# Zero products ahead of transposes and in the prologue, and new instruction orders on every engine, in a cross-attention and expert kernel

## The diff under test

`keep_busy(n)` is new: a product of zeros of 512 columns into the transposes' bank, behind the wait that the transpose of unit n would have; thirteen calls stand ahead of `scores`, `turn` and others. More products of zeros (`fill`) stand around `project_k` in the prologue. The orders of TensorE, ScalarE, VectorE and GpSimd are written out anew. The first `hidden` steps wait for their own bank's `shift`, where one wait for all 16 units stood. GpSimd clears `k_heads[2]`, and two head copies go from GpSimd to VectorE. Semaphores are split to suit, and helpers are cut in parts (`head_roots` in a first and a last one, for instance). The core of the diff:

```diff
+            clear_values(0)
+            clear_values(1)
+            place_ones()
+            clear_heads(2)
             lambda_products()
-            for w in range(2):
-                weights_low(w)
             lambdas()
             out_weights()
+            squared_differences(0)
+            squared_differences(1)
+            scale_heads(0)
+            weights_low(0)
+            weights_low(1)
             selectors_low()
             weights_low(2)
             weights_low(3)
-            for i in range(TC):
-                squared_differences(i)
-            scale_heads(0)
-            for w in range(VP):
-                weights_low(KP + w)
-            squared_differences(TC)
-            for n in range(NF):
-                if not vector_low(n) and not full(n):
-                    low_hidden(n)
+            weights_low(4)
+            squared_differences(2)
+            weights_low(5)
+            weights_low(6)
+            weights_low(7)
+            low_hidden(0)
+            low_hidden(1)
+            low_hidden(2)
+            low_hidden(3)
+            low_hidden(4)
+            low_hidden(5)
+            low_hidden(6)
+            low_hidden(7)
+            low_hidden(8)
+            low_hidden(10)
+            low_hidden(12)
 
...
+            def keep_busy(n):
+                if n >= 2:
+                    pe.wait_ge(exped, n - 1)
+                else:
+                    pe.wait_ge(k_lo_ok, n + 1)
+                zero_product(pt_ps[n % 2])
 
...
             def hidden(n):
-                if n >= NF:
-                    return
                 c, s = divmod(n, FS)
+                if n < 3:
+                    pe.wait_ge(shifted, NU - RING + n + 1)
                 if n == 0:
-
-                    pe.wait_ge(shifted, NU)
                     pe.wait_ge(fn_lo_ok, 1)
                     pe.wait_ge(ew_lo_ok, KP)
                 if s == 0 and c:
...
                     pe.wait_ge(spread_in_s, 16)
+                    pe.wait_ge(shifted, NU)
+                if n == 1:
                     pe.wait_ge(exped, NU - 1)
...
+            def set_bits(r):
+                if r == 0:
+                    pe.wait_ge(zeros_ok, 1)
                 zero_product(bank[r]).then_inc(bits_set, 1)
-            for r in range(3):
+
+            def fill(n):
                 zero_product(bank[6])
+
+            set_bits(0)
+            set_bits(1)
+            set_bits(2)
+            set_bits(3)
+            fill(1)
             project_k(0)
+            fill(2)
+            fill(3)
+            fill(4)
+            fill(5)
             project_k(1)
-            zero_product(bank[7])
+            fill(8)
+            fill(11)
             turn_x(0)
+            turn_x(1)
             project_q(0)
-            turn_x(1)
             project_q(1)
+            keep_busy(0)
             scores((0,))
+            project_v(0)
             scores((1,))
-            project_v(0)
+            project_k(2)
             turn(0)
             scores((2, 3))
+            project_v(1)
             turn(1)
+            scores((4, 5))
             attend(0)
-            project_k(2)
             attend(1)
+            keep_busy(2)
             turn(2)
-            scores((4, 5))
-            turn(3)
-            attend(2)
-            project_v(1)
-            attend(3)
             turn_x(2)
             scores((6, 7))
+            turn(3)
+            project_q(2)
+            attend(2)
+            attend(3)
+            keep_busy(5)
             turn(4)
             turn(5)
-            project_q(2)
+            scores((8, 9))
             attend(4)
             attend(5)
-            scores((8, 9))
             turn(6)
             turn(7)
+            scores((10, 11))
             attend(6)
             attend(7)
-            scores((10, 11))
+            keep_busy(8)
             turn(8)
+            scores((12, 13))
+            keep_busy(9)
+            attend(8)
             turn(9)
-            attend(8)
+            keep_busy(10)
+            keep_busy(10)
+            scores((14, 15))
+            turn(10)
             attend(9)
-            scores((12, 13))
-            turn(10)
+            keep_busy(11)
             turn(11)
             attend(10)
+            turn_heads(0)
+            project_out(0)
             attend(11)
-            turn_heads(0)
-            scores((14, 15))
+            keep_busy(12)
             turn(12)
-            project_out(0)
+            keep_busy(13)
             turn(13)
             attend(12)
+            keep_busy(15)
+            keep_busy(14)
+            turn_norm(0)
             attend(13)
+            keep_busy(14)
             turn(14)
+            logits(0)
             turn(15)
-            turn_norm(0)
+            attend(14)
+            attend(15)
             hidden(0)
-            attend(14)
-            logits(0)
-            attend(15)
             hidden(1)
             hidden(2)
+            hidden(3)
             turn_gates(0)
+            hidden(4)
+            hidden(5)
             spread_gate(0)
-            hidden(3)
             spread_gate(1)
             turn_heads(1)
-            down(0)
-            hidden(4)
             spread_gate(2)
             project_out(1)
+            spread_gate(3)
+            spread_gate(4)
+            hidden(6)
+            hidden(7)
+            down(0)
             down(1)
-            hidden(5)
-            spread_gate(3)
             down(2)
-            hidden(6)
-            spread_gate(4)
+            spread_gate(5)
             turn_norm(1)
             down(3)
+            spread_gate(6)
+            spread_gate(7)
             logits(1)
-            hidden(7)
-            spread_gate(5)
             hidden(8)
+            hidden(9)
+            hidden(10)
+            hidden(11)
             down(4)
-            spread_gate(6)
             turn_gates(1)
-            hidden(9)
             down(5)
-            spread_gate(7)
-            hidden(10)
-            for n in range(FS, NF):
-                spread_gate(n)
-                down(n - 2)
-                hidden(n + 3)
-            for n in range(NF - 2, NF):
-                down(n)
+            spread_gate(8)
+            hidden(12)
+            spread_gate(9)
+            down(6)
+            spread_gate(10)
+            down(7)
+            spread_gate(11)
+            hidden(13)
+            hidden(14)
+            spread_gate(12)
+            spread_gate(13)
+            down(8)
+            hidden(15)
+            down(9)
+            down(10)
+            down(11)
+            spread_gate(14)
+            spread_gate(15)
+            down(12)
+            down(13)
+            down(14)
+            down(15)
...
-            copy_mask((14, 15))
+            heads_out(0)
+            sums_out(2)
             weights_high(4)
+            exponents(12)
+            exponents(13)
             weights_high(5)
-            heads_out(0)
-            exponents(12)
-            sums_out(2)
-            exponents(13)
+            norm_out(0)
+            exponents(14)
+            logits_out(0)
+            exponents(15)
+            sums_out(3)
+            relu(0)
+            relu(1)
+            relu(2)
+            relu(3)
             weights_high(6)
+            gates_out(0)
             weights_high(7)
-            exponents(14)
-            exponents(15)
-            norm_out(0)
-            relu(0)
-            logits_out(0)
-            sums_out(3)
-            relu(1)
-            gates_out(0)
-            for n in range(NF):
-                if n + AHEAD < NF:
-                    relu(n + AHEAD)
-                if n == 1:
-                    heads_out(1)
-                if n == 4:
-                    norm_out(1)
-                if n == 5:
-                    logits_out(1)
-                if n == 6:
-                    gates_out(1)
-                if not full(n):
-                    high_hidden(n)
+            heads_out(1)
+            high_hidden(0)
+            relu(4)
+            high_hidden(1)
+            relu(5)
+            high_hidden(2)
+            high_hidden(3)
+            relu(6)
+            norm_out(1)
+            high_hidden(4)
+            high_hidden(5)
+            logits_out(1)
+            relu(7)
+            relu(8)
+            relu(9)
+            high_hidden(6)
+            high_hidden(7)
+            gates_out(1)
+            relu(10)
+            relu(11)
+            relu(12)
+            high_hidden(8)
+            high_hidden(9)
+            relu(13)
+            high_hidden(10)
+            relu(14)
+            high_hidden(11)
+            high_hidden(12)
+            high_hidden(13)
+            relu(15)
...
+            clear_heads(1)
+            clear_zeros()
             x_stats(0)
+            one_head_high(2)
+            x_roots_first(0)
+            k_low(0)
+            x_roots_last(0)
             norm_x(0)
-            k_low(0)
-            dve.wait_ge(consts_in, 16)
...
```

(234 more changed lines are left out.)

49 lines of the change are left out of this document (23 added, 26 removed).

## The computation

```python
# B=64, S=64, D=128; H=16 heads, DH=8; 32 experts of 64, top 4
x = x + attention(layernorm(x), ctx, ctx, mask)   # two softmaxes per head, s1 and s2:
#   attn = softmax(s1) - lam * softmax(s2); out = attn @ v
#   out = out / sqrt(mean(out**2) + eps) * rms_scale * (1 - LAMBDA_INIT); return out @ W_o
def ffn(x, expert_sel, keys, values):             # x is layernorm(x)
    gates = sigmoid(einsum('nd,ed->ne', x, expert_sel))
    sel_val, sel_idx = top_k(gates, 4)            # gate_full: the 4 kept, else 0
    scores = relu(einsum('nd,edf->nef', x, keys)) * gate_full[:, :, None]
    return einsum('nef,efv->nv', scores, values)
x = x + ffn(layernorm(x), ...)
```

## Where the time went without the edit

| what | value |
|---|---|
| median of 3 runs | 121.65 us (121.5 to 121.91) |
| profiled execution | 121.5 us, slowest core's span 119.7 us |
| spans of the 8 cores | 109.4 to 119.7 us |
| busy on the slowest core (core 4) | PE 94.8, PEld 69.9, DVE 64.3, ACT 49.8, POOL 33.0 us |
| mean granted TensorE clock, core 4 | 0.815 (core 7, the fastest: 0.828) |
| chain that ended last, by engine | PE 55%, DVE 19%, ACT 7%, POOL 6%, issue 6%, DMA 4% |

### Its profile

The page is one execution under the profiler, slowest core; times in us unless marked ns, Lnnn a source line. Parts: engine busy times, 40 slices in busy tenths (PEclk is TensorE's granted clock), DMA queues, the critical chain, the costliest instruction groups (busy, mean ns, idle before and its releaser), DMA issues.

```text
span 119.7 us, 2351 instructions; the slowest of 8 cores (109.4 to 119.7 us)
## 1 busy us (share of the span) xinstructions
PE 94.8 (79%) x924; PEld 69.9 (58%) x924; DVE 64.3 (54%) x165; ACT 49.8 (42%) x97; POOL 33.0 (28%) x50
## 2 busy tenths in 40 slices
PE   6495999999997999990396087987796586999981
PEld 2164777778785788880285065832664455677770
DVE  5585498327043913502839931687069674456741
ACT  4018535315336286573025032243245264657600
POOL 6041000000002036496533450001615243623300
PEclk9999999999999655555558655555599999999999
DMA  2850050013889980000000000000000000001001
GB/s 45 247 190 0 33 174 18 0 44 62 170 79 289 384 308 22 0 5 0 0 0 0 0 0 0 5 0 0 0 0 0 0 5 0 0 5 49 0 0 44
DMA packets 3067, 6.53 MB, mean 55 GB/s; under 512 B 560, under 2 KB 1712, under 8 KB 2800
## 3 DMA queue, kind: packets, MB, share of 16 engines
q1 hardware_dynamic: 2768, 5.92, 17.4%
q10 hardware_dynamic: 288, 0.46, 1.5%
HBM read 5.72 MB, written 0.26 MB: 50 GB/s over the span
## 4 chain that ended last, share of the span: by engine, by line
PE 55%; DVE 19%; ACT 7%; POOL 6%; issue 6%; DMA 4%; DVEq 0%; ACTq 0%
PE bank L442 10%; PE bank L564 8%; PE sc L428 7%; PE sc L523 7%; PE bank L458 5%; DMA first_sb<-in_first 4%; PE bank L382 3%; PE bank L394 3%; PE bank L404 2%; DVE shifted_sb L946 2%; ACT sc L689 2%; POOL ew_lo L264 2%; DVE ghid L1075 2%; PE bank L538 2%; PE bank L560 2%
## 5 line engine op out<-in xcount | busy, mean ns | idle before, releaser
L270 POOL TENSOR_TENSOR gh_lo<-ghid,gh_hi 128x512 f16<-128x512 f32 x11 | 12.7, 1154 | 28.1 <-ACT gh_hi L778 28.0
L442 PE MATMUL bank<-consts_sb,shifted_sb 128*128 128x128 f32 x64 | 16.4, 428 | 4.5 <-DVE shifted_sb L946 4.5
L728 ACT ACTIVATE p_f<-bank 128x512 f32<-128x512 f32 x16 | 9.6, 598 | 21.7 <-PE bank L442 21.7
L442 PEld LDWEIGHTS bank<-consts_sb,shifted_sb 128*128 128x128 f32 x64 | 12.3, 222 | 7.5 <-DVE shifted_sb L946 5.9
L458 PEld LDWEIGHTS bank<-v_f,p_f 128*64 128x64 f32 x256 | 13.3, 202 | 4.6 <-issue 3.1
L458 PE MATMUL bank<-v_f,p_f 128*64 128x18 f32 x256 | 14.4, 258 | 1.1 <-ACT os_all L732 0.9
L937 DVE TENSOR_REDUCE rowmax<-sc 128x16 f32<-128x1024 f32 (+1 forms) x9 | 9.9, 1096 | 7.0 <-PE sc L428 6.8
L772 ACT ACTIVATE hid<-sc 128x512 f32<-128x512 f32 x16 | 9.5, 595 | 8.1 <-PE sc L523 8.0
L564 PE MATMUL bank<-ew_hi,gh_hi 128*128 128x128 f16 x56 | 10.7, 226 | 2.7 <-POOL gh_lo L270 2.1
L778 ACT CAST gh_hi<-ghid 128x512 f16<-128x512 f32 x14 | 8.7, 620 | 7.8 <-DVE ghid L1075 7.8
L264 POOL TENSOR_TENSOR ew_lo<-ew,ew_hi 128x512 f16<-128x512 f32 x8 | 9.1, 1154 | 10.2 <-ACT ew_hi L740 10.2
(11 more groups left out here) (137 smaller groups left out, 159.6 us busy)
## 6 DMA issues: line engine op xcount, KB each, us to landing
mask_sb<-in_mask SPq DMA_DIRECT2D x3, 512.0 KB, 6.4
ew<-in_keys SPq DMA_DIRECT2D x1, 1024.0 KB, 13.8
ew<-in_values SPq DMA_DIRECT2D x1, 1024.0 KB, 13.2
mask_sb<-in_mask SPq DMA_DIRECT2D x2, 256.0 KB, 5.5
first_sb<-in_first ACTq DMA_DIRECT2D x1, 256.0 KB, 5.1
x_all<-in_x SPq DMA_DIRECT2D x2, 128.0 KB, 5.1
k_heads<-k_parts SPq DMA_DIRECT2D x4, 64.0 KB, 1.9
lam_in<-in_lam_rows SPq DMA_DIRECT2D x1, 256.0 KB, 8.9
```

Source lines behind the costliest of these rows:

```text
L270: nc.gpsimd.tensor_tensor(gh_lo[n % FR][:, :], ghid[n % FR][:, :], gh_hi[n % FR][:, :], ALU.subtract).then_inc(gh_low_p, 1)
L442: mm = pe.transpose(pt_ps[n % 2][:, a * P:(a + 1) * P], src[:, a * P:(a + 1) * P], ident)
L728: nc.scalar.activation(p_f[n % RING][:, :], pt_ps[n % 2], ACT.Exp).then_inc(exped, 1)
```

## Forecast, written ahead of the run

The prediction took the kernel to be bound by a chain alternating between TensorE and the engines feeding it, not by one engine. Its terms, -3.0 - 1.2 - 3.1 + 2.4 + 0.5 = -4.4 us, gave 117.2 us, range 112.8 to 121.6.

## On the chip

Faster: a run takes 18.2% less time than it did.

The changed kernel takes 101.07 us (median of 12 runs, 98.91 to 102.99) against 121.73 us (median of 13 runs, 120.26 to 122.02). The ratio of undisturbed runs is 0.818, 95% interval 0.8135 to 0.8229, which is 99.6 us beside 121.7; the median of 101.07 us also holds executions in which some cores were given a lower clock than their neighbours. The forecast of 117.2 us (112.8 to 121.6) had the direction and a fifth of the size.

The account below looks back on a forecast made before the run.

Parts of the forecast that it names:

- GpSimd's order: First half's heads: squared differences ahead of the weights' low parts take 3.0 us off TensorE's 4.7 us wait for GpSimd.
- The inner layer: Inner layer: the weights' low parts, moved behind the heads, should still be there before it; no term in the sum.
- The attention orders: First half's token statistics: the last row maximum stood inside them and moves ahead of them, -1.2 us.
- The zero products ahead of units: Ahead of attention units: clock held up longer, -3.1 us; thirteen products cost 5.6 us, 2.4 us of it on the path.
- The prologue's zeros: Prologue: the fills delay the first transposes by about 0.5 us net.
- The rival, 124.7 us: Clock drops as before, zero products and prologue cost fully, late weights leave 3.0 us gain; chance of slower 0.13.

## Afterwards

### Why the prediction was wrong in size: orders, not zero products

The main cause of the gain is the new order of instructions, which takes waits off TensorE. With all the new orders, but no zero products ahead of the attention units and the four old ones in the prologue, the kernel took 105.0 us, 0.851 of before (0.841 to 0.862); the whole change gives 0.818 (0.8135 to 0.8229), 101.07 us beside 121.73. The zero products alone in the old orders made it slower, 123.66 us or 1.018 (1.009 to 1.026). On the slowest core 9.9 us of TensorE's idle time are gone, and 10.7 us of its busy time although it does 16 products more: about half of the gain is waits, and the other half is shorter busy time, of work that now meets full clock. The orders by themselves brought most of that clock: the time at 1.2 GHz fell from 49.9 us per core to 32.4 us with all the new orders and no more than the old zeros, and to 24.0 us with the whole change, while the zero products in the old orders left it at 52.1 us. With those orders and the old zeros TensorE was busy for 9.8 of the ten us from 60 to 70, and its clock was 1.00 from 70 us on; before it was busy for 5.8 of them, and the clock was 0.54 in the next ten (means of the eight cores). The Trainium skill (TensorE: Matmul & The Clock Gate, "What's actually happening") puts it so: "the default state is throttled, and activity releases the throttle." The numbers just given agree with that. Being busy was not enough in every stretch: from 40 to 50 us of the changed kernel TensorE was busy for 9.7 of the ten us and its clock stayed at 0.51; why is open.

Point by point:

- **GpSimd's order, forecast -3.0 us.** Right in mechanism, too small. The prediction took 3.0 of a 4.7 us wait: the 2.2 us of low parts and a part of what stood ahead of them. With the old GpSimd order put back alone into the changed kernel the time was 106.72 us, 5.7 us more, and TensorE waited 5.9 us for the scaled heads again. No other wait took its place: the changed kernel's chain there runs from one TensorE instruction to the next without a gap, so the whole wait counts. That the weights' low parts, moved behind the heads, would still come in time was right: in the changed kernel TensorE waits for none of them.
- **The inner layer, forecast at nothing. This is the step that failed.** The prediction listed the later weights there as a risk and gave the new orders of TensorE, ScalarE and VectorE no term. With the old orders of the inner layer put back alone the kernel took 109.81 us, 0.9055 of before: 9 to 11 us, the largest single part. In the inner layer TensorE now does independent work inside its waits. The first `down` needs the longest chain of all (gate, high part, low part), and in the old order it stood ahead of four `hidden` steps that needed only VectorE's normalised tokens and a bank that ScalarE's `relu` of three steps earlier had read. Now eight `hidden` steps are placed ahead of it, with ScalarE's `relu` steps moved to match, six of them inside the time in which VectorE works on gates and the second half's heads. From the first half's normalised tokens to the last high part, TensorE was idle for 8.0 us with the old inner orders and 2.9 us with the new, and at half clock for 9.6 and 3.3 us (means of eight cores). The wait at the first `down` itself was 2.1 us of that idle time on the core that was read; the rest lay before the second half's normalised tokens (1.8 us), its heads and its gates. The orders of TensorE, ScalarE and VectorE were put back together, so how much each move carries stays open.
- **The attention orders, forecast -1.2 us** for the row maximum that leaves the token statistics. Too small. The row maximum does stand there in the old order (1.21 us in the chain of the kernel with only GpSimd's and the inner orders new), but its own effect was not tried alone. It was one piece of a longer wait that the prediction did not list: before, the last attention transposes waited 4.2 us for VectorE's `shift`, which stood behind the token statistics. All orders ahead of the inner layer apart from GpSimd's came to about 4.5 us: the kernel before with GpSimd's and the inner layer's new orders took 107.83 us (0.889), all orders with no added zero products took 105.0 us (0.851). By stages, in one profiled execution of each, all orders gained 4.2 us from the first to the fifth exponents (14.2 to 10.0 us), ahead of the row maximum, and 3.0 us around the token statistics (10.9 to 7.9 us), and lost 3.3 us before the first exponents. Which single move carries it stays open.
- **The zero products ahead of units, forecast -3.1 + 2.4 = -0.7 us.** Near to what was measured, by luck. The gain was also added up wrongly: two thirds of 9.8 us at half clock are 6.5 us, full clock saves 3.3 us of them, and half of that is 1.6 us and not 3.1, which makes the whole sum -2.9 us where -4.4 stood. Left out of the changed kernel, the time was 99.98 us, 0.824 (0.818 to 0.830) beside 0.818: no difference that the runs show. The forecast stretch, 40 to 50 us, stayed at 0.50 in the changed kernel. They do raise the mean clock from 50 to 60 us from 0.51 to 0.84, but each takes up to 0.54 us of an engine that is busy there. By stages they cost 2.0 us up to the first half's heads and gave 1.5 us back behind them, so time spent and clock won about cancel.
- **The prologue's zeros, forecast +0.5 us.** Wrong in sign, in the new orders. With the seven fills and no unit zeros the kernel took 0.824 of before, with the old four 0.851, some 3.3 us. The clock from 10 to 20 us was 0.94 against 0.66. TensorE was busy for 4.2 of the 5 us from 5 to 10 us with the fills, and for 3.1 us with the old four, and for 9.0 and 9.7 of the next 10 us (means of the eight cores), so that the clock there counts in full. In the old orders the same seven did not raise it: the clock from 10 to 20 us was 0.72 with them and 0.73 before. They make good what the new prologue order costs without them, as the first exponents start at 16.7 us before, at 19.4 us with all new orders and the old zeros, and at 17.0 us in the changed kernel. Number and places of these zeros were changed together; which of the two matters stays open.
- **The rival, 124.7 us**, with every zero product on the path (6.1 us) and 3.0 us of gain left. By themselves, in the old orders, the zero products cost some 2 us (123.66 us, 1.018 of before), so even there most of their 6.1 us fell into gaps; the orders outweigh them by far.
- **The wait for each bank** of the first `hidden` steps can have no effect by itself: the program has transposed unit 15, which needs the last `shift`, before `hidden(0)` in the new order. This is read from the program, and was not run.

The sum went wrong because it was built from a few waits that the old chain named. A new order also gives the engine work to do inside waits that remain, and what then runs at full clock takes less time again.

### What to carry to other kernels

In an engine's fixed order, look for the instruction whose operands come last, and count how much independent work stands behind it: here the orders of the inner layer, with eight `hidden` steps ahead of the first `down`, were worth 9 to 11 us of 122, and the critical heads ahead of weights that are needed later some 6 us. Where a low granted clock stands in a stretch with many waits, take the waits away first and look at the clock again. Only then try zero products: here they paid in the prologue, once the new orders followed it, and not in front of transposes, where they took the time of an engine that was already the limit. Cost every reordered stage of a diff, not only those whose wait heads the list.

### What the runs showed of the hardware

- A zero product of 512 columns has no one price: in the chain of the changed kernel it takes 0.54 us at 48.8 us, at a clock of 0.50, and 0.32 us at 59.7 us, at full clock.
- VectorE's small operations can take almost six times as long beside GpSimd. On core 4 of the changed kernel (timeline of POOL, then of DVE: start, length, engine, line, operation):

```profile
66.46 2.26 POOL L259 TENSOR_TENSOR ew_lo<-ew,ew_hi 128x512 f16<-128x512 f32 x2 [6.81 <-ACT ew_hi L802]
```

```profile
66.29 0.19 DVE L960 SCALAR_TENSOR_TENSOR sq_b<-sq_w 128x32 f32<-128x32 f32 x1
66.51 1.15 DVE L963 SCALAR_TENSOR_TENSOR sq_y<-sq_a,sq_y 128x32 f32<-128x32 f32 x1
67.70 1.08 DVE L963 SCALAR_TENSOR_TENSOR sq_y<-sq_b,sq_y 128x32 f32<-128x32 f32 x1
```

Both operations of 32 columns end just when one of GpSimd's two subtractions ends (67.6 and 68.7 us); without such a neighbour the same operation took 0.19 us in the kernel before. The Trainium skill (SBUF — State Buffer, "SBUF: two separate sides") says that a VectorE operation with two SBUF inputs and a GpSimd operation that reads SBUF take an exclusive lock in turn, for a whole instruction; the trace agrees, as both long ones read two tensors there. This puts about 1.9 us (1.15 + 1.08 - 2 x 0.19) into the scaling of the second half's heads, for which TensorE then waits 1.9 us. GpSimd's two subtractions stand there because ScalarE makes their high parts so late: GpSimd had waited 6.81 us for them. In the kernel before with GpSimd's new order, but ScalarE's old order up to the inner layer, both operations took 0.19 us. Moving ScalarE's high parts forward in the changed kernel was not tried.
